# Biased attention: the first head's scores over eight PSUM banks, the bias in fourteen slabs a head

**Trace summary.** The page is one execution under the profiler, slowest core; times in us unless marked ns, Lnnn a source line. Parts: engine busy times, 40 slices in busy tenths (PEclk is TensorE's granted clock), DMA queues, the critical chain, the costliest instruction groups (busy, mean ns, idle before and its releaser), DMA issues. The chain is left out here.

```text
span 1403.4 us, 30971 instructions
## 1 busy us (share of the span) xinstructions
PE 1281.0 (91%) x12035; PEld 926.7 (66%) x12035; DVE 923.6 (66%) x1890; ACT 850.2 (61%) x1543; POOL 106.8 (8%) x168
## 2 busy tenths in 40 slices
PE   5999998999999976999898986899999999997588
PEld 5988886555555434656765764577777777775488
DVE  6355554999999514654665464899999999972510
ACT  4555552887888861433543451588888888885232
POOL 3000001100000001110111011000000000000100
PEclk9999999999999986999999997799999999998889
DMA  3899985504150016542344307799999999938141
GB/s 113 281 293 297 291 286 180 82 13 59 25 110 2 2 36 258 214 180 91 120 149 161 108 0 309 268 361 371 348 368 353 377 355 352 375 112 309 83 151 34
DMA packets 84896, 276.25 MB, mean 197 GB/s; under 512 B 10076, under 2 KB 53472, under 8 KB 78464
## 3 DMA queue, kind: packets, MB, share of 16 engines
q1 hardware_dynamic: 84768, 274.48, 56.4%
HBM read 229.36 MB, written 45.09 MB: 196 GB/s over the span
## 5 line engine op out<-in xcount | busy, mean ns | idle before, releaser
L650 ACT ACTIVATE ctx_tiles_then_probT<-banks 128x512 f32<-128x512 f32 (+1 forms) x400 | 213.8, 586 | 55.8 <-PE banks L543 55.3
L2226 ACT ACTIVATE biased_scores<-biased_scores,biased_neg_max 128x896 f32<-128x896 f32 x224 | 234.5, 1047 | 20.6 <-DVE biased_neg_max L2263 20.6
L2257 DVE CUSTOM_DVE_ANT_0 biased_scores<-banks,biased_scores 128x896 f32<-128x896 f32 x224 | 243.4, 1089 | 0.0
L2179 PE MATMUL banks<-ident,biased_scores 128*128 128x128 f32 x1568 | 221.2, 281 | 3.6 <-ACT biased_probT L2233 3.5
L703 DVE TENSOR_REDUCE gqa_chunk_max<-banks 128x1 f32<-128x1024 f32 (+1 forms) x182 | 209.2, 1162 | 18.0 <-PE banks L515 13.6
L2179 PEld LDWEIGHTS banks<-ident,biased_scores 128*128 128x128 f32 x1568 | 169.6, 142 | 57.3 <-issue 57.3
L2233 ACT COPY biased_probT<-banks 128x512 f32<-128x512 f32 x224 | 131.4, 587 | 53.1 <-PE banks L2179 51.0
L2270 DVE COPY biased_probT<-banks 128x384 f32<-128x384 f32 x224 | 124.4, 556 | 32.9 <-PE banks L2179 29.3
L2193 PE MATMUL banks<-biased_probT,biased_wq_then_v 128*32 128x128 f32 x3136 | 119.6, 276 | 0.7 <-DVE biased_probT L2270 0.7
L490 PE MATMUL banks<-ctx_parts_then_keys,kv_parts_then_qb 128*128 128x448 f32 (+1 forms) x504 | 108.4, 372 | 0.0
L2193 PEld LDWEIGHTS banks<-biased_probT,biased_wq_then_v 128*32 128x32 f32 x3136 | 89.5, 109 | 19.6 <-issue 18.6
(11 more groups left out here) (356 smaller groups left out, 1828.1 us busy)
## 6 DMA issues: line engine op xcount, KB each, us to landing
biased_scores<-in_bias SPq DMA_DIRECT2D x112, 896.0 KB, 6.8
keys_scratch<-keys_out SPq DMA_DIRECT2D x140, 224.0 KB, 3.4
biased_keys<-keys_scratch SPq DMA_DIRECT2D x16, 1568.0 KB, 9.4
loc_wqkv<-in_loc_Wqkv SPq DMA_DIRECT2D x6, 3072.0 KB, 10.2
biased_scores<-in_moe_W SPq DMA_DIRECT2D x13, 1024.0 KB, 6.8
ctx_tiles_then_probT<-in_ctxT SPq DMA_DIRECT2D x14, 896.0 KB, 6.0
values_scratch<-_then_weights_then_v_raw SPq DMA_DIRECT2D x7, 1792.0 KB, 7.6
_then_weights_then_v_raw<-values_scratch SPq DMA_DIRECT2D x16, 784.0 KB, 8.8
```

The costliest lines, as they stand in the source:

```text
L650: act.activation(probT[n % PT].rearrange("p b s -> p (b s)")[:, 0:wide], c.bank(4 + n % TURNED)[:, 0:wide], ACT.Exp).then_inc(exped, 1)
L2179: mm = pe.transpose(turn_bank[u][:, (b - b0) * S:(b - b0 + 1) * S], region(e)[:, b * P:(b + 1) * P], c.ident[:, :])
L2226: act.activation(region(e), region(e), ACT.Exp, bias=neg_max[h % 2][:, 0:1]).then_inc(exped, 1)
L2257: dve.tensor_tensor_reduce(part, c.ps[:, first:first + 2, 0:HALF_RUN], part, 1.0, LOWEST, ALU.add, ALU.max, unit_max[h % 2][:, n:n + 1]).t ...
```

**Starting point.**

| what | value |
|---|---|
| median of 3 runs | 1400.7 us (1400.05 to 1406.25) |
| the profiled execution | 1405.11 us, span 1403.4 us |
| PE busy | 1281.0 us, 91% of the span |
| DVE busy | 923.6 us, 66% |
| ACT busy | 850.2 us, 61% |
| DMA, biased_scores<-in_bias | x112, 896.0 KB each, median 6.8 us to landing |

**Task.**

```python
# x_q: (1, 128, 256), x_kv: (1, 12544, 256), bias: (1, 16, 128, 12544)
q = split(x_q @ Wq.T)
k = split(x_kv @ Wk.T)
v = split(x_kv @ Wv.T)
scores = jnp.einsum('bhqd,bhkd->bhqk', q, k) / math.sqrt(DK) + bias
p = jax.nn.softmax(scores, axis=-1)
o = jnp.einsum('bhqk,bhkd->bhqd', p, v)
```

**Modification.** The bias slab becomes one unit (896 columns, 3,584 bytes a row) instead of two, so a head has fourteen transfers, each with its own semaphore; `keep` waits for the slab of its own unit. In the first 16 units, every second pair of units has its scores in banks 4 to 7, which no turn uses yet, so that a pair waits for the units of two pairs earlier instead of one. The first pair of the loop, units 16 and 17, stands in banks 0 to 3 and waits for units 12 and 13 only. The first turn waits for unit 14 to be kept, as its banks held that unit.

```diff
-SLABS = 7
+SLABS = 14
-SLAB = 2 * RUN
+SLAB = RUN
...
+        def score_bank(a, tile):
+
+            return tile + 4 * (a < A_LEAD and a // 2 % 2)
...
                 for j in range(SLABS):
-                    if j == 2:
+                    if j == 4:
                         sp.wait_ge(v_placed, h + 1)
                         load_values(c, sp, v_dram, h + 2)
-                    sp.wait_ge(turned[1], UNITS * h + 2 * j + 2)
+                    sp.wait_ge(turned[1], UNITS * h + j + 1)
                     load_slab(c, sp, bias, h + 2, j)
...
                 for tile in range(TILES):
-                    if a >= 2 and tile % 2 == 0:
+                    if a > A_LEAD and tile % 2 == 0:
                         pe.wait_ge(kept, a - 1 + tile // 2)
+                    elif a >= 4 and tile % 2 == 0:
+                        pe.wait_ge(kept, a - 3 + tile // 2)
                     lo = VW * tile
-                    pe.matmul(c.bank(tile)[:, 0:HALF_RUN], c.q_high[lo:lo + SPLIT * HD, h // GRP, qs],
+                    pe.matmul(c.bank(score_bank(a, tile))[:, 0:HALF_RUN], c.q_high[lo:lo + SPLIT * HD, h // GRP, qs],
...
-                    mm = pe.matmul(c.bank(tile)[:, 0:HALF_RUN], c.q_low[lo:lo + HD, h // GRP, qs],
+                    mm = pe.matmul(c.bank(score_bank(a, tile))[:, 0:HALF_RUN], c.q_low[lo:lo + HD, h // GRP, qs],
...
             def turn(e):
                 pe.wait_ge(exped, e + 1)
+                if e == 0:
+                    pe.wait_ge(kept, A_LEAD - 1)
...
             def keep(a):
                 h, n = divmod(a, UNITS)
-                if n % 2 == 0:
-                    dve.wait_ge(slab_in[h % 2][n // 2], 16 * (h // 2 + 1))
+                dve.wait_ge(slab_in[h % 2][n], 16 * (h // 2 + 1))
...
-                first = n % 2 * 2
+                first = score_bank(a, n % 2 * 2)
```

**Forecast.** TensorE was taken to bound the turns, busy all 24.40 us of a head, while the first pass had waits. Gains of 6.4 and 2.8 us, less 0.6, gave 1400.7 - 8.6 = 1392 us, range 1388 to 1403.

**Effect.** New time over old: 0.9938, so faster.

The changed kernel takes 1393.3 us (median of 20 runs, 1391.5 to 1409.7) against 1405.1 us for the kernel before in the same comparison (20 runs, 1398.3 to 1417.9). The ratio is 0.9938, 95% interval 0.9918 to 0.9959, so the change saves 0.6%, some 8.7 us. One thing is needed to read the medians: executions of both kernels differ in the clock that TensorE was granted over the whole run, and among those at 0.960 or more the median is 1400.1 us before (24 of 51 runs, from the later comparisons) and 1392.9 us after (17 of 20), which is 7.2 us.

What follows compares the result with a forecast made beforehand.

Steps and rivals of the forecast that it cites:

- The first term: First head's pass: with eight banks VectorE adds without a gap, so the first exponential starts 6.4 us sooner.
- The second term: First turn: TensorE waits only for unit 14 and one exponential of about 1.0 us, saving another 2.8 us.
- the rest reaches the end: After the first turn: the gain left after taking off 0.6 us reaches the end, everything behind being a TensorE chain.
- the foreseen stall: Second turn: a short stall, as VectorE must add unit 16 before it can copy; 0.6 us taken off.
- The doubt about the DMA: Bias transfers in a head's time: smaller rows move 4% less, DMA share rises to about 0.99, which just fits.
- its way to slower: Smaller rows cost 10%: fourteen heads lose 0.7 us each, time about 1402; slower by over 0.5% given 0.11.
- The likelier case: Whole kernel: faster by over 0.5%, chance 0.62, against 0.27 for within 0.5%.

**Why the prediction was right, and which step was mis-sized.**

**The main cause.** The gain comes from the eight banks in the first head's pass, and hardly from anything else. With four banks TensorE could refill two banks only after VectorE had added what was in them, and VectorE then waited for the refill, so that two adds 1.02 us apart were followed by the next pair's 2.08 us after the second; the fourteen units and the maximum took 20.96 us. With eight banks TensorE is a pair ahead, VectorE's adds follow each other 1.02 us apart, and the same pass takes 14.58 us (the pass is counted from the first head's first add to its first exponential). A kernel with the banks and the old seven slabs has the same 14.59 us and ran at 0.9930 of the time before (0.9902 to 0.9958), 1392.9 us beside the changed kernel's 1393.1; one with fourteen slabs and the old banks kept 20.97 us and ran at 0.9981 (0.9955 to 1.0007). The first ten runs of the kernel with the banks alone had said less, 0.9978 (0.9935 to 1.0021), because five of them lay at 1406 to 1410 us; its two profiles take 531.3 and 531.7 us from the first add to the end, the changed kernel's three 531.3 to 531.7, and the kernel before 538.7.

**The first term was right.** The prediction took 14 adds at 1.02 us plus 0.3 for the maximum and said 6.4 us sooner for the first exponential. It was 6.38 us. The spacing of two adds that stood back to back in the old trace was a fair price for all of them, because TensorE makes a pair's scores in less than the 2.04 us that VectorE needs for a pair, even at the granted clock of 0.50 (1.2 GHz) at which it stands for all but the first 1.4 us of the pass: between pairs it still waits 0.28 us for VectorE.

**The second term was right at its place and mis-sized at the end.** A turn is the transposing of one unit's probabilities on TensorE. The prediction added 2.8 us because the first turn would no longer stand behind scores (of units 16 and 17) that wait for units 14 and 15 to be added, and took off 0.6 for a stall of the second turn. The turn did come 2.73 us sooner relative to the exponential. Of that, 0.77 us came without the looser wait: in the kernel with eight banks and the old wait the gap was 3.19 us against 3.96. The looser wait brings the other 1.96 us. But putting the old wait back cost only 0.3 us from the first add to the end (531.9 against 531.6 us), and the kernel's time, 0.9947 of the time before (0.9915 to 0.9979), can't be told from the changed kernel's beside it, 0.9942 (0.9907 to 0.9976). The step that failed is "the rest reaches the end": 0.9 us were lost over the turns and 1.1 us behind them, in all 2.0 in place of the 0.6 foreseen, so the trace's net gain is 7.1 us and not 8.6 (the two gains together, 9.1 us, were foreseen as 9.2).

**Where those 2.0 us went.** The first 0.9 us are not the foreseen stall: the first 14 transposes, which are the first two turns, take 3.58 us, and took 3.61 before. The third and fourth turns, first of before, whose first turn starts at 889.64, then of the changed kernel, whose first turn starts at 875.19:

```profile
893.92 0.98 PE L2179 MATMUL banks<-ident,biased_scores 128*128 128x128 f32 x7
895.84 0.98 PE L2179 MATMUL banks<-ident,biased_scores 128*128 128x128 f32 x7
```

```profile
879.75 1.68 PE L2187 MATMUL banks<-ident,biased_scores 128*128 128x128 f32 x7
882.36 0.99 PE L2187 MATMUL banks<-ident,biased_scores 128*128 128x128 f32 x7
```

The fourth turn starts 6.20 us behind the first before and 7.17 us behind it now, and the last turn 391.0 and 391.9 us: the loss is all there by the fourth turn and does not grow. It is TensorE's clock. In both kernels it fell to half (granted 0.50) about 1.4 us after the first add, when TensorE had stood waiting for VectorE; after the first turn it stayed there for 3.9 us before, 6 us now, and 4.3 us in the changed kernel with the old wait, where the fourth turn stands 6.40 us behind the first. The third turn ran at that clock in the changed kernel, 1.68 us for 7 transposes in place of 0.98. The Trainium skill (TensorE: Matmul & The Clock Gate, "What's actually happening") states that the default is the throttled state and that activity releases it. The trace agrees in this order: 0.50 while TensorE waits for VectorE between pairs, and 1.00 only when it has worked almost without a wait for some time, here 6 us from the first turn.

The other 1.1 us are lost behind the last turn. The windows from the last turn to the feed-forward stage and from there to the experts, first of the changed kernel's second profile, then of before, PE clock third from the right:

```profile
1266.80:1279.80 13.00, 5.20 (x42) 2.96 (x40) 3.78 (x13) 2.43 (x4) 0.00 (x0) 0.63 0.90 364
1279.80:1326.00 46.20, 27.04 (x131) 23.26 (x131) 21.94 (x63) 14.55 (x32) 5.31 (x14) 0.72 0.25 102
```

```profile
1280.60:1293.30 12.70, 4.96 (x41) 2.87 (x39) 3.76 (x13) 2.43 (x4) 0.00 (x0) 0.71 0.91 356
1293.30:1339.00 45.70, 26.52 (x132) 22.62 (x133) 21.99 (x63) 14.56 (x32) 5.33 (x14) 0.76 0.26 108
```

The same code gets a mean clock of 0.63 and 0.72 in place of 0.71 and 0.76, and takes 59.2 us in place of 58.4. The split is not the same every time: in the changed kernel's third profile the two stretches are 11.7 us at 0.78 and 47.3 us at 0.68, 59.0 in all. All five profiles whose first turn starts 1.2 us behind the exponential have 123.7 to 124.0 us behind the last turn, the other three 122.8 to 123.0. That the stretch is longer and the clock lower in it is shown; that the clock is what makes it longer is read from these rows, and why it moved with the start of the turns stays open, as no run tried it.

**The doubt about the DMA was right to be a doubt only.** The prediction saw the DMA share of a head's time rise from 0.96 to about 0.99 with rows of 3,584 bytes, and its way to slower had 0.7 us a head lost. The rows move at 407 GB/s against 418 in the first pass, 3% less, the share in a head's time is 0.96 to 0.97 and not 0.99, and the turns of the kernel with only the slabs changed take 391.1 us against 391.0. The Trainium skill (DMA: Bandwidth & Descriptors, "Specifications") puts the smallest transfer that runs at line rate at 512 bytes. Rows of 3,584 bytes are well above that, and the trace agrees to within the 3%.

**The likelier case and the range.** The forecast of 1392 us for a kernel at 1400.7, with a range of 1388 to 1403, stands beside 1393.3 measured. That it is so close is partly luck. The gain in the trace is 7.1 us where 8.6 was forecast, and the runs at a clock of 0.960 or more say the same: 1400.1 before less 1392.9 is 7.2 us, and in the two later comparisons it is 6.1 and 7.0. The 8.7 us of the ratio hold a part that goes with the clock of the whole run. By the trace the gain is 0.5%, just at the bound of the case that the forecast put at 0.62, faster by over 0.5%; the ratio's interval, 0.9918 to 0.9959, has values on both sides of it.

**What stays open: how often a run is slowed ahead of the stage.** The medians of the 20 runs differ by 11.8 us, more than the trace's gain, as 11 of before's 20 took 1404 to 1409 us. In the later comparisons 25 of 51 runs of before had a whole-run clock of 0.955 to 0.959 and took 1403 to 1408 us; of the changed kernel's 39 runs none did (four lay at 0.943 to 0.946 and 1406 to 1410 us). In the profiles such a loss of some 5 us stands ahead of the stage, in code that is the same in all kernels, and the eight banks with seven slabs had it in one of two profiles. So the change does not rule it out, but whether it makes it rarer, and so brings a part of the 11.8 us, is not shown.

**What to carry to other kernels.**

In a pass that has no other use for its PSUM banks, give the producer a second set of them: the price is read from the trace as the wait between two bursts less the distance within one, times the number of waits (here 2.08 - 1.02 = 1.06 us, six times, or 6.4 us). It comes back whole only where the producer makes a burst in less time than the consumer needs for it, as here even at half clock. Look for an engine that waits for a transfer before cutting it finer; here none did, and the cut did nothing. When a part of a change starts TensorE sooner after a stretch at half clock, look at when the clock comes back before the gain is counted, and compare two profiles from a mark inside the stage, not by their spans.

**What the runs showed of the hardware.**

- With eight banks TensorE's clock came back near 22 us after the first add both when the first turn started at 15.8 us and when it started at 17.8 us; 1.96 us of earlier start were worth 0.3 us at the end. In the kernel before the first turn started at 24.9 us and the clock came back at 28.8.
- A busy TensorE is not one at full clock: in the changed kernel's first pass it was busy for 3.44 of 4.00 us (864 to 868 us) at a granted clock of 0.50, and the same clock held with 2.57 of 4.00 us busy in the kernel with four banks and fourteen slabs (880 to 884 us).
- The stages ahead of the change, whose code is the same, differed by over 5 us between profiles. Part of it is seen in one stretch at the very start, 30 to 35 us, where before had a PE clock of 0.83 and the changed kernel 1.00. In all three profiles whose stage starts late it is 0.75 to 0.83 there, and in all five that start early 1.00. Before, then the changed kernel:

```profile
30.00:35.00 5.00, 3.24 (x16) 2.81 (x15) 4.97 (x8) 1.37 (x3) 3.26 (x4) 0.83 0.11 25
```

```profile
30.00:35.00 5.00, 3.24 (x23) 3.24 (x23) 4.37 (x7) 1.68 (x4) 2.45 (x4) 1.00 0.32 69
```

- Ten runs were not enough to see a gain of 0.5%: the kernel with eight banks and seven slabs had a ratio of 0.9978 with an interval over 1 in its first ten runs and 0.9930 in its next twelve.
